# A mixture of experts in 35 slots of 256 rows and 7 of 128 instead of 42 of 256, the half slots with their two input parts side by side

**Profiler page.** One profiled execution on the slowest core, in us unless ns is written; L12 is line 12 of the kernel. 1 busy time (PEld: TensorE's weight loads), 2 busy tenths in 40 slices (PEclk: granted clock), 3 DMA queues, 4 the chain that ended last, 5 costly groups with the idle time before them and its releaser, 6 DMA issues.

```text
span 1657.8 us, 33832 instructions
## 1 busy us (share of the span) xinstructions
PE 1399.6 (84%) x9820; PEld 1229.4 (74%) x9820; DVE 1260.6 (76%) x2540; ACT 919.7 (55%) x2505; POOL 481.4 (29%) x628
## 2 busy tenths in 40 slices
PE   6777776676369999996723999999999999999996
PEld 4444443333158988885623999999999999999996
DVE  0479999999768788774653878878878878878885
ACT  1223223322146666663533777777777777777774
POOL 1125554445400000001673222322322322322322
PEclk9889876666579999997966999999999999999998
DMA  4477865556211111113538677676776777777772
GB/s 155 109 181 202 208 140 131 121 122 147 62 35 36 33 37 31 35 26 107 184 121 262 191 227 222 196 231 217 197 232 215 197 233 214 198 236 211 198 238 43
DMA packets 172706, 256.05 MB, mean 154 GB/s; under 512 B 26462, under 2 KB 124652, under 8 KB 172524
## 3 DMA queue, kind: packets, MB, share of 16 engines
q1 hardware_dynamic: 157196, 235.15, 47.6%
q0 software_dynamic: 15456, 20.27, 7.6%
HBM read 202.31 MB, written 53.06 MB: 154 GB/s over the span
## 4 chain that ended last, share of the span: by engine, by line
PE 58%; DVE 20%; POOL 6%; issue 5%; DMA 5%; SPq 4%; ACT 1%; POOLq 0%; DVEq 0%; ACTq 0%
PE bank L957 29%; PE bank L982 15%; DVE mem L1499 4%; DVE mem L1501 3%; DVE mem L1478 3%; DVE sc L1480 3%; POOL xs_d L1392 3%; SPq L516 2%; PE bank L646 2%; PE bank L768 2%; DMA a_d<-mem 1%; PE bank L788 1%; PE bank L747 1%; PE bank L949 1%; SPq L509 1%
## 5 line engine op out<-in xcount | busy, mean ns | idle before, releaser
L957 PE MATMUL bank<-xmh,w12h 128*128 128x256 f32 x1344 | 381.7, 284 | 1.4 <-DVE xml L1797 1.4
L957 PE MATMUL bank<-xmh,w12l 128*128 128x256 f32 x1344 | 381.6, 284 | 0.0
L957 PE MATMUL bank<-xml,w12h 128*128 128x256 f32 x1344 | 381.4, 284 | 0.0
L1415 POOL DMA_INDIRECT out_rows<-mem,idm x84 | 142.0, 1691 | 446.8 <-ACT mem L1274 402.3
L957 PEld LDWEIGHTS bank<-xmh,w12h 128*128 128x128 f32 x1344 | 259.1, 193 | 1.8 <-DVE xml L1797 1.8
L1816 DVE SCALAR_TENSOR_TENSOR mem<-bank,mem 128x256 f32<-128x256 f32 x336 | 161.8, 482 | 129.0 <-ACT mem L1245 129.0
L957 PEld LDWEIGHTS bank<-xml,w12h 128*128 128x128 f32 x1344 | 259.1, 193 | 0.0
L957 PEld LDWEIGHTS bank<-xmh,w12l 128*128 128x128 f32 x1344 | 259.0, 193 | 0.0
L1245 ACT ACTIVATE mem<-bank,mem 128x256 f32<-128x256 f32 x336 | 158.6, 472 | 172.4 <-PE bank L957 154.8
L1797 DVE TENSOR_TENSOR w12l<-w,w12h 128x512 fp32r<-128x512 f32 x336 | 218.0, 691 | 24.8 <-ACT w12h L1262 24.8
L1262 ACT CAST w12h<-w 128x512 fp32r<-128x512 f32 x336 | 191.5, 622 | 29.0 <-DMA w<-in_w 29.0
(11 more groups left out here) (183 smaller groups left out, 2834.9 us busy)
## 6 DMA issues: line engine op xcount, KB each, us to landing
w<-in_w SPq DMA_DIRECT2D x84, 1024.0 KB, 6.9
w3s<-in_w SPq DMA_DIRECT2D x42, 1024.0 KB, 5.3
mem<-qkv_d SPq DMA_DIRECT2D x34, 768.0 KB, 8.9
qkv_d<-mem SPq DMA_DIRECT2D x70, 192.0 KB, 2.7
mem<-xs_d SPq DMA_DIRECT2D x42, 258.0 KB, 3.2
mem<-in_xp SPq DMA_DIRECT2D x19, 384.0 KB
mem<-in_b SPq DMA_DIRECT2D x42, 128.0 KB, 5.1
us_d<-mem SPq DMA_DIRECT2D x35, 128.0 KB, 2.4
```

Of the source, the lines that this page charges most:

```text
L957: last = pe.matmul(ps, w[c], x[c], start=(q == 0), stop=(q == len(parts) - 1))
L1415: nc.gpsimd.indirect_dma_start(out=out_f[:, :], out_offset=bass.IndirectOffsetOnAxis(ap=idm[s][m][:], axis=0), in_=ym[s][:, m], in_offset= ...
```

**Old kernel.**

- time, median of 3: 1659.02 us
- profiled execution: 1659.88 us
- its span: 1657.8 us
- TensorE matmul, busy: 1399.6 us (84%)
- VectorE, busy: 1260.6 us (76%)
- ScalarE, busy: 919.7 us (55%)
- GpSimd, busy: 481.4 us (29%)
- moved by DMA: 256.05 MB, 154 GB/s

**Reference program.**

```python
def moe(x, router_w, router_b, W1, b1, W2, b2, W3, b3):   # D_MODEL 256, D_FF 1024, 8 experts, top 2
    logits = x @ router_w + router_b
    topv, topi = jax.lax.top_k(logits, TOP_K)
    topw = jax.nn.softmax(topv, axis=-1)
    onehot = jax.nn.one_hot(topi, N_EXPERTS, dtype=x.dtype)
    comb = jnp.einsum('bsk,bske->bse', topw, onehot)
    h1 = jnp.einsum('bsd,edf->ebsf', x, W1) + b1[:, None, None, :]
    h2 = jnp.einsum('bsd,edf->ebsf', x, W2) + b2[:, None, None, :]
    h = h2 * jax.nn.silu(h1)
    eo = jnp.einsum('ebsf,efd->ebsd', h, W3) + b3[:, None, None, :]
    return jnp.einsum('bse,ebsd->bsd', comb, eo)
```

**Modification.** Slots come in groups of six, five full and one half, seven times. A half slot loads and turns 128 rows. In its up part one matmul streams the rounded rows and their remainders side by side (256 columns) against the rounded weights, and a second streams the 128 rounded rows against the weights' remainders; ScalarE copies the sums of the remainder columns out of PSUM, VectorE adds them to the others, and SiLU and product read that sum from SBUF. Its down part has one block of rows. The table now finds the full slots and half slots of each expert. The loops run over groups of six instead of pairs.

```diff
-MT = (2 * ROWS + E * (R - 1)) // R
+SIX = 6
+MT = 7 * SIX
+FULL = MT // SIX * (SIX - 1)
+HALF = MT // SIX
+EXTRA = 3
...
-SPARE = MT - 2 * ROWS // R
+SPARE = 7
...
-def each_tile(eng, lo, hi, body):
-
-    body(lo, lo % 2)
-    body(lo + 1, (lo + 1) % 2)
-    end = lo + 2 + (hi - lo - 2) // 2 * 2
-    with pairs(eng, lo + 2, end) as i:
-        body(i, lo % 2)
-        body(i + 1, (lo + 1) % 2)
-    if end < hi:
-        body(hi - 1, (hi - 1) % 2)
+def each_slot(eng, body):
+
+    for k in range(SIX):
+        body(0, k)
+    with eng.Fori(0, HALF - 2) as p:
+        for k in range(SIX):
+            body(p + 1, k)
+    for k in range(SIX):
+        body(HALF - 1, k)
+
+
+def slot(p, k):
+
+    return SIX * p + k, k % 2
+
+
+def rows_in(k):
+
+    return R // 2 if k == SIX - 1 else R
+
+
+def sent_before(p, k, s):
+
+    slots = [n for n in range(k) if n % 2 == s]
+    per_six = 96 if s == 0 else 80
+    return per_six * p + 32 * len(slots)
...
-            xmh, xml = (own(f"xm{n}", [128, KC * R], F32R)[:] for n in "hl")
+            xmx = own("xmx", [128, 2, KC * R], F32R)[:]
+            xmh, xml = xmx[:, 0, :], xmx[:, 1, :]
...
+        both = [carve(region_m, 128, 2, R // 2) for s in range(2)]
...
-            def load_x(j, s):
+            def load_x(j, s, rows):
                 ex = expert(j)
-                at = sp.value_load(row_u[0:1, bass.ds(j, 1)], min_val=0, max_val=XROWS - R)
-                sp.dma_start(xm[s][:], xs_d[bass.ds(at, R), :].rearrange("(m p) n -> p m n", p=128))\
-                  .then_inc(m_x[s], 16)
+                at = sp.value_load(row_f[0:1, bass.ds(j, 1)], min_val=0, max_val=XROWS - R)
+                sp.dma_start(xm[s][:, 0:rows // 128, :],
+                             xs_d[bass.ds(at, rows), :].rearrange("(m p) n -> p m n", p=128)).then_inc(m_x[s], 16)
...
-            def m_up(j, s):
+            def m_up(p, q):
+                j, s = slot(p, q)
+                rows = rows_in(q)
                 pe.wait_ge(m_xT, j + 1)
                 for k in range(FC):
                     pe.wait_ge(m_wlo, WP * j + k + 1)
@@ -967,31 +1008,41 @@
                     for n in range(2):
                         wh, wl = ([w[s][:, n * KC + c, k * 128:(k + 1) * 128] for c in range(KC)]
                                   for w in (w12h, w12l))
-                        xh, xl = ([x[:, c * R:(c + 1) * R] for c in range(KC)] for x in (xmh, xml))
-                        last = three(psH[k % 4][:, n * R:(n + 1) * R], wh, wl, xh, xl)
+                        if rows == R:
+                            xh, xl = ([x[:, c * R:(c + 1) * R] for c in range(KC)] for x in (xmh, xml))
+                            last = three(psH[k % 4][:, n * R:(n + 1) * R], wh, wl, xh, xl)
+                        else:
+                            for c in range(KC):
+                                x = xmx[:, :, c * R:c * R + rows]
+                                pe.matmul(psH[k % 4][:, n * R:(n + 1) * R].rearrange("p (a b) -> p a b", a=2), wh[c], x,
+                                          start=(c == 0), stop=False, skip_group_check=True)
+                                last = pe.matmul(psH[k % 4][:, n * R:n * R + rows], wl[c], x[:, 0], start=False,
+                                                 stop=(c == KC - 1), skip_group_check=True)
                     last.then_inc(m_h, 1)
...
-            def m_down(j, s):
+            def m_down(p, q):
+                j, s = slot(p, q)
                 need(pe, m_yo, j - 1)
                 pe.wait_ge(m_w3lo, W3P * (j + 1))
-                for m in range(2):
+                for m in range(rows_in(q) // 128):
                     parts = [(k, h, w) for k in range(FC) for h, w in ((hTh, w3h[s]), (hTh, w3l[s]), (hTl, w3h[s]))]
-                    for q, (k, h, w) in enumerate(parts):
-                        if m == 0 and q % 3 == 0:
+                    for n, (k, h, w) in enumerate(parts):
+                        if m == 0 and n % 3 == 0:
                             pe.wait_ge(m_hl, FC * j + k + 1)
                         last = pe.matmul(psY[s][:, m * D:(m + 1) * D], h[:, k, m * 128:(m + 1) * 128],
-                                         w[:, k, :], start=(q == 0), stop=(q == len(parts) - 1))
+                                         w[:, k, :], start=(n == 0), stop=(n == len(parts) - 1))
                 last.then_inc(m_y, 1)
...
+            def m_part_out(p, q, k):
+                if rows_in(q) < R:
+                    j = slot(p, q)[0]
+                    act.wait_ge(m_h, FC * j + k + 1)
+                    need(act, m_hT, FC * j + k - 1)
+                    parts = bank[2 + k % 4][:, :].rearrange("p (n a r) -> p n a r", n=2, a=2)
+                    act.copy(both[k % 2][:], parts[:, :, 1, :]).then_inc(m_part, 1)
+
+            def m_silu(p, q, k):
+                j, s = slot(p, q)
                 if k == 0:
                     act.wait_ge(m_w[s], (j - s) * 16 + 32)
-                act.wait_ge(m_h, FC * j + k + 1)
+                if rows_in(q) == R:
+                    act.wait_ge(m_h, FC * j + k + 1)
+                    gate = bank[2 + k % 4][:, 0:R]
+                else:
+                    act.wait_ge(m_sum, FC * p + k + 1)
+                    gate = both[k % 2][:, 0, :]
                 need(act, m_hT, FC * j + k - 1)
-                act.activation(sil[k % 2][:], bank[2 + k % 4][:, 0:R], ACT.Silu, bias=b1s[s][:, k:k + 1])\
+                act.activation(sil[k % 2][:, 0:rows_in(q)], gate, ACT.Silu, bias=b1s[s][:, k:k + 1])\
                    .then_inc(m_sil, 1)
 
-            def m_hhigh(j, k):
+            def m_hhigh(p, q, k):
+                j, rows = slot(p, q)[0], rows_in(q)
                 act.wait_ge(m_hT, FC * j + k + 1)
                 if k == 0:
                     need(act, m_y, j)
-                act.copy(hTh[:, k, :], hT[k % 2]).then_inc(m_hh, 1)
-
-            def m_in(j, s):
+                act.copy(hTh[:, k, 0:rows], hT[k % 2][:, 0:rows]).then_inc(m_hh, 1)
...
-            def m_tile(j, s, last=False):
+            def m_slot(p, q):
+                j, s = slot(p, q)
+                last = isinstance(j, int) and j == MT - 1
+                after = (p, q + 1) if q + 1 < SIX else (p + 1, 0)
+                m_part_out(p, q, 0)
                 for k in range(FC):
-                    m_silu(j, s, k)
+                    if k + 1 < FC:
+                        m_part_out(p, q, k + 1)
+                    m_silu(p, q, k)
                     if k:
-                        m_hhigh(j, k - 1)
+                        m_hhigh(p, q, k - 1)
...
-            cd(v.tensor_tensor(cmp[:], count[:].unsqueeze(2).to_broadcast([128, E, 36]),
-                               expc[:, E:E + 36].unsqueeze(1).to_broadcast([128, E, 36]), ALU.is_gt))
+            place_no = expc[0:1, E + 72:E + 72 + 48]
+            cd(v.tensor_tensor(cmp[:], count[:].unsqueeze(1).unsqueeze(3).to_broadcast([128, 2, E, 36]),
+                               expc[:, E:E + 72].rearrange("p (a i) -> p a i", a=2).unsqueeze(2)
+                               .to_broadcast([128, 2, E, 36]), ALU.is_gt))
             cd(v.tensor_reduce(ntile[:], cmp[:], AX.X, ALU.add))
-            cd(v.tensor_tensor_scan(tend[:], route_f[:, 128:128 + E], ntile[:], 0.0, ALU.mult, ALU.add))
-            cd(v.tensor_scalar(jump[:], ntile[0:1, :], -float(R), float(CAP), ALU.mult, ALU.add))
+            pairs_e = ntile[0:1, 1, :]
+            cd(v.tensor_tensor(single[:], ntile[0:1, 0, :], pairs_e, ALU.subtract))
+            ones = route_f[0:1, 128:128 + E]
+            cd(v.tensor_tensor_scan(tend[:, 0, :], ones, pairs_e, 0.0, ALU.mult, ALU.add))
+            cd(v.tensor_tensor_scan(tend[:, 1, :], ones, single[:], 0.0, ALU.mult, ALU.add))
+            cd(v.tensor_scalar(jump[:], pairs_e, -float(R), float(CAP), ALU.mult, ALU.add))
             v.tensor_tensor(spare_u[:], count[0:1, :], expc[0:1, 0:E], ALU.add)
 
-            cd(v.tensor_tensor(ecmp[:], expc[0:1, E + 36:E + 36 + MT].unsqueeze(2).to_broadcast([1, MT, E]),
-                               tend[0:1, :].unsqueeze(1).to_broadcast([1, MT, E]), ALU.is_ge))
+            total_p, total_s = tend[:, 0, E - 1:E], tend[:, 1, E - 1:E]
+            shape = [1, FULL + EXTRA, E]
+            cd(v.tensor_tensor(ecmp[:], place_no[:, 0:FULL + EXTRA].unsqueeze(2).to_broadcast(shape),
+                               tend[:, 0, :].unsqueeze(1).to_broadcast(shape), ALU.is_ge))
             cd(v.tensor_reduce(eidx[:], ecmp[:], AX.X, ALU.add))
-            cd(v.tensor_scalar(eidx_u[:], eidx[:], float(E - 1), None, ALU.min))
-            cd(v.tensor_tensor(ecmp[:], ecmp[:], jump[:].unsqueeze(1).to_broadcast([1, MT, E]), ALU.mult))
-            cd(v.tensor_reduce(eidx[:], ecmp[:], AX.X, ALU.add))
-            v.scalar_tensor_tensor(row_u[:], expc[0:1, E + 36:E + 36 + MT], float(R), eidx[:], ALU.mult, ALU.add)\
-             .then_inc(d_exp, 1)
+            cd(v.tensor_scalar(eidx[:], eidx[:], float(E - 1), None, ALU.min))
```

(206 more changed lines are left out.)

31 lines of the change are left out of this document (14 added, 17 removed).

**Outcome.** The kernel needs nearly the same time, 0.24% more.

The changed kernel took 1663.84 us (median of 12 runs, 1659.62 to 1667.68) against 1659.05 us (12 runs, 1656.16 to 1662.92) before: a ratio of 1.0024, 95% interval 1.0015 to 1.0033. It is slower by 4 us by the ratio, 4.8 by the medians; 1642 us was forecast.

What follows compares the result with a forecast made beforehand. TensorE was taken to pace full slots and VectorE to end half slots at about 15 us. From 1659 us, minus 22 for half slots, plus 5 for table and clock: 1642 us, range 1629 to 1655.

Steps and rivals of the forecast that it cites:

- the sum: Whole kernel: 1659 us before, minus 22 us saved by half slots, plus 5 us of costs, giving 1642 us.
- The saving of the half slots: Expert stage: 2.7 us saved in each half slot, 19 us, plus 3 us more in the last slot.
- The 7 us that TensorE alone would have given back: Expert stage: TensorE's shorter work alone would save 7 us in each of seven half slots, 50 us.
- the reason given: Half slots: VectorE and ScalarE still split a slot's full weights, so much less than 50 us is saved.
- The table: Before the expert loads: about 25 more tiny VectorE operations, 5 us, of which 3 to 5 us come through.
- The clock behind half slots: Expert stage: TensorE idles in half slots, so some following up matmuls run at a lower clock, about 3 us.
- The way to a slower kernel that was named: Half slots: six serial ScalarE and VectorE steps, 2.2 us per chunk, 20 us a half slot, about 1680 us; slower: 0.09.

**Why the prediction was wrong.**

**The main cause, a term that the sum did not have: the return of a long loop.** The prediction added up what the half slots save and what the table and the clock cost. That the loops go from bodies of two slots to bodies of six stood in it at nothing, without a reason. It costs about 19 us. In the changed kernel TensorE stands still each of the four times that it goes back to the start of its six-slot body (3.8 to 4.5 us, 16.4 in all) and then runs its next up part at a granted clock of 0.85 to 0.88, 13.2 to 13.5 us instead of 11.5. Writing TensorE's loop out, all 42 slots one after the other, took the kernel to 1649.98 us, ratio 0.9936; writing out VectorE's and ScalarE's loops too took it to 1644.90 us, ratio 0.9909, against 1.0024 for the change as it was made. The difference of 0.0115 is 19.1 us, 15 to 23 by the intervals. The kernel before, with no half slot but with six slots in TensorE's loop, took 1692.91 us, ratio 1.0192: 32 us for four returns. With four slots in the loop it took 1660.36 us, no difference. So it is the length of the body, not the half slot.

Most of it is TensorE's. In one profiled execution of each, the expert stage, from its first up part to the end of the span, took 758.0 us in the changed kernel, 744.1 with TensorE's loop written out and 740.5 with all three: 13.9 us and 3.6. In the time of the whole kernel the second step is not clear of the noise (0.9936 and 0.9909, with intervals that touch); that VectorE had three waits of 2.0 to 2.6 us at its own returns, which then vanished, is shown by the traces.

That TensorE waits there for its instructions is a reading of the traces: TensorE's gaps go with the return alone, and one 16 KB packet of instructions moves inside the gap that was looked at.

The Trainium skill, "Runtime: NRT & Kernel Launch", section "Instruction fetch mechanics", says that instructions are fetched ahead in order only, and that a taken branch to code outside the window held stalls until the target is fetched. The trace agrees in kind: about nine 16 KB instruction packets in each turn of the long loop, none in 500 us of the loop of two slots, none in 400 us of the loop of four, and waits only at the returns; the same code in a straight line moves its instructions too and TensorE shows no wait for them.

**The sum was also short by its own terms.** It put 3 to 5 us on the larger table and 3 on the clock, 6 to 8 together, but took 5; with all of them it would have come to 1643 to 1645 us.

**The saving of the half slots: right in size.** It was put at 22 us, with VectorE ending a half slot in about 15 us. A half slot took 14.77 us where no return follows. Written out, with the larger table, the changed kernel is 16.1 us faster than the kernel before written out (1644.90 against 1661.01 us); the table alone costs about 4.7, so the half slots, with the clock that they cost, give some 20.8 us. The profiled executions put it lower: 740.5 against 757.7 us for the expert stage, 17.2 us. The 7 us that TensorE alone would have given back in a half slot did not come. The trace agrees with the reason given, that the full weights of a slot still have to be split: VectorE works back to back, 1.40 us a chunk, on additions that a full slot does not have and on weights' remainders that do not halve. But ScalarE is as full, 12.54 us busy of 14.80 against VectorE's 12.33, and no run separates the two.

**The table: right in size.** 3 to 5 us were to come through of 5. The first slot started 4.8 us later, and 24 tiny operations put into the old kernel's table cost 4.7 us (ratio 1.0027, 1.0013 to 1.0040). Part of the way was not foreseen: the transfer of the first input rows went from 2.84 to 5.60 us, probably because the weight loads, moved later, run beside it.

**The clock behind half slots: right in size, but not where most of it fell.** It was put at 3 us in all. With all loops written out, four of the first up parts behind a half slot were seen at 12.63, 12.58, 11.76 and 12.83 us and the other two were as short as the third, against 11.52 for an undisturbed one: some 4 us. In the changed kernel they took 11.8 us behind the two half slots with no return and 13.2 to 13.5 behind the four with one.

**The way to a slower kernel that was named did not happen.** It was six steps in a row between ScalarE and VectorE, 2.2 us for each of eight chunks and 20 us a half slot. Chunks overlap and took 1.40 us. The kernel became slower by a way that was not on the list.

What stays open: why a half slot with no return behind it costs clock in some groups and not in others, and whether VectorE or ScalarE ends it.

**What to carry to other kernels.**

A change that lengthens a loop's body has a cost apart from the work in it: look up what the body holds in instructions on each engine, look whether the profile moves instructions while the loop runs, and if a pattern needs a long period, write it out instead of looping over it. Here that turned a change 4 us slower into one 15.5 us faster. When a forecast sum fails although each of its terms was measured as forecast, look for idle time that names no releaser, at the places where the program's text, not its data, jumps. The missing name is only a hint; writing the loop out is the test.

**What the runs showed of the hardware.**

The length that TensorE's loop may have lies between four and six slots here: 592 matmuls with their weight loads return with no wait at all, 888 wait 5.5 us at each return (22.1 us in eight waits, two for each return). The changed kernel's body, with a half slot in it, has 830 and waits 3.8 to 4.5 us.

A wait that names no releaser, "issue" in the profile, need not be a wait for instructions. In the kernel before with TensorE's, ScalarE's and VectorE's loops written out, ScalarE's waits in the expert stage are 123.4 us of "issue" (41 times) and 42.4 us for TensorE's up part; in the kernel before itself they are 9.0 us (3 times) and 154.8 us. The idle time is about the same under another name, and the kernel's time did not change (1661.01 against 1660.44 us).

A matmul of 128 columns hardly saves time when it stands between matmuls of 256. In a half slot's up part, TensorE's timeline reads (start first; L1017 is the wide one, L1019 the narrow one):

```profile
1207.11 0.33 PE L1017 MATMUL bank<-xmx,w12h 128*128 128x256 f32 x1
1207.28 0.22 PE L1019 MATMUL bank<-xmx,w12l 128*128 128x128 f32 x1
1207.34 0.34 PE L1017 MATMUL bank<-xmx,w12h 128*128 128x256 f32 x1
1207.51 0.22 PE L1019 MATMUL bank<-xmx,w12l 128*128 128x128 f32 x1
```

The narrow one gives way after 0.06 us, but the wide one before it now lasts 0.17 us instead of 0.12, so a pair takes 0.23 us against 0.24 for two wide ones. What this cost the half slot no run shows; TensorE also stood idle there, waiting for VectorE (2.5 us in the first half slot).
